# Routing per batch inside the output projection, with Wo merged during attention, in a fused cross-attention and mixture-of-experts kernel

**Trace summary.** The page is one execution under the profiler, slowest core; times in us unless marked ns, Lnnn a source line. Parts: engine busy times, 40 slices in busy tenths (PEclk is TensorE's granted clock), DMA queues, the critical chain, the costliest instruction groups (busy, mean ns, idle before and its releaser), DMA issues. The chain is left out here.

```text
span 1859.6 us, 29535 instructions
## 1 busy us (share of the span) xinstructions
PE 1637.0 (88%) x11205; PEld 1464.5 (79%) x11206; DVE 1013.3 (54%) x2261; ACT 786.7 (42%) x1797; POOL 654.6 (35%) x690
## 2 busy tenths in 40 slices
PE   4799999999999999999999996896089999999980
PEld 1799998998999999999989995675067788888760
DVE  4667677677777677677687664755111111111115
ACT  2365665655556556556556554323011111111110
POOL 3122223223232332233232322121756625625506
PEclk8799999999999999999999998897589999999995
DMA  6740010010010010100100001871543323223019
GB/s 228 237 143 9 9 41 9 9 44 9 7 44 9 12 38 9 34 19 9 41 9 9 9 9 43 271 194 56 154 172 146 126 108 141 107 73 141 34 56 300
DMA packets 78213, 144.90 MB, mean 78 GB/s; under 512 B 8496, under 2 KB 46016, under 8 KB 78064
## 3 DMA queue, kind: packets, MB, share of 16 engines
q1 hardware_dynamic: 65566, 98.27, 16.9%
q0 software_dynamic: 10944, 43.05, 6.7%
q10 hardware_dynamic: 1586, 2.01, 0.4%
HBM read 93.50 MB, written 46.14 MB: 75 GB/s over the span
## 5 line engine op out<-in xcount | busy, mean ns | idle before, releaser
L1585 PE MATMUL ps_h<-w,x_slotsT 128*128 128x512 f32 x1152 | 275.3, 398 | 11.9 <-POOL w L1486 10.2
L558 POOL TENSOR_TENSOR prob<-ipa_exp,rsum 112x8 f32<-112x8 f32 x128 | 25.9, 202 | 721.8 <-DVE rsum L719 721.8
L694 DVE TENSOR_TENSOR pT_l<-ps_ring,pT_h 125x448 fp32r<-125x448 f32 x384 | 237.7, 620 | 68.6 <-ACT pT_h L611 67.9
L1585 PEld LDWEIGHTS ps_h<-w,x_slotsT 128*128 128x128 f32 x1152 | 217.8, 191 | 57.7 <-issue 10.9
L800 PE MATMUL ps_ring<-ident,prob 112*125 112x112 f32 x1536 | 228.6, 272 | 4.5 <-POOL prob L562 4.5
L562 POOL TENSOR_SCALAR prob<-prob,rsum 112x746 f32<-112x746 f32 x256 | 227.5, 902 | 0.0
L623 ACT ACTIVATE prob<-ps_s,nmax 112x746 f32<-112x746 f32 x256 | 226.0, 885 | 0.0
L800 PEld LDWEIGHTS ps_ring<-ident,prob 112*125 112x125 f32 x1536 | 208.1, 190 | 7.3 <-issue 6.5
L611 ACT CAST pT_h<-ps_ring 125x448 fp32r<-125x448 f32 x384 | 206.7, 539 | 13.5 <-PE ps_ring L800 4.9
L809 PE MATMUL ps_ring<-pT_h,V 125*128 125x224 f32 x768 | 181.4, 282 | 24.3 <-DVE pT_l L694 23.1
L809 PEld LDWEIGHTS ps_ring<-pT_h,V 125*128 125x128 f32 x768 | 148.9, 194 | 40.7 <-DVE pT_l L694 38.9
(11 more groups left out here) (206 smaller groups left out, 3306.4 us busy)
## 6 DMA issues: line engine op xcount, KB each, us to landing
stage<-in_L_ffn_c_fc POOLq DMA_DIRECT2D x6, 3072.0 KB, 11.5
slots_scratch<-zero SPq DMA_DIRECT2D x1, 15104.0 KB, 46.6
stage<-in_L_ffn_c_proj POOLq DMA_DIRECT2D x6, 1536.0 KB, 7.5
x_slots<-slots_scratch SPq DMA_DIRECT2D x34, 256.0 KB, 2.7
slots_scratch<-y SPq DMA_DIRECT2D x32, 256.0 KB, 2.0
oT_scratch<-oT SPq DMA_DIRECT2D x64, 112.0 KB, 2.3
o_raw<-oT_scratch SPq DMA_DIRECT2D x8, 896.0 KB, 10.0
stage<-in_L_ffn_c_fc SPq DMA_DIRECT2D x2, 3072.0 KB, 12.7
```

Source lines behind the costliest of these rows:

```text
L694: last = nc.vector.tensor_tensor(pT[1][at], ps[0:KC, 0:4 * TQ].rearrange("p (c n) -> p c n", c=4), pT[0][at].bitcast(F32), ALU.subtract)
L1585: mm = nc.tensor.matmul(ps_h[:, j], xT[:, a, c], W1[buf][:, m, c, j * 512:(j + 1) * 512], start=(n == 0), stop=(n == 3 * XC - 1))
```

**Old kernel.**

| what | us |
|---|---|
| median of three runs | 1862.15 |
| the profiled execution's own time | 1861.21 |
| its span | 1859.6 |
| last matmul of attention issued at | 1149.57 |
| first transpose of o_down (Wo's merge) | 1159.96 |
| last product of batch 0 in the projection | 1183.55 |
| first product of batch 1 | 1185.00 |
| last gate group (x16 matmuls) of the projection begins | 1281.40 |
| first indirect DMA of the routing, and how long it took | 1298.49, 10.64 |
| last indirect DMA of the routing | 1346.57 |
| first transpose of the experts | 1354.14 |

**Task.**

```python
# x = layernorm(x); LoRA terms of rank 32 are added to each projection
q_in = x @ Wq + lora(x);  k_in = org_ctx @ Wk + lora(org_ctx);  v_in = org_ctx @ Wv + lora(org_ctx)
out = attention(q_in, k_in, v_in) + attention(q_in, ipa_ctx @ Wk_ipa, ipa_ctx @ Wv_ipa)   # ipa_ctx: last 4 rows
x = x0 + out @ Wo + bo + out @ o_down @ o_up * (alpha / RANK)
xf = layernorm(x).reshape(1792, 512)
scores = softmax(xf @ w_gate)                       # 8 experts
weights, idx = top_k(scores, 2)
h = expert_rows(xf, idx) @ c_fc[e]                  # 512 x 1536
a, g = split(h); y = (silu(a) * g) @ c_proj[e]      # 768 x 512
x = x + sum over the 2 experts of weights * y
```

**Change tried.**

- Wo is loaded, merged with its LoRA term and split in attention's last batch: ten more items in its schedule (two transposes of o_down, eight LoRA products), with their copies on ScalarE and VectorE. The first attention output needed by the projection is loaded and split there too.
- The projection routes batch after batch: VectorE chooses the experts of a batch and places its rows while TensorE goes on with the next batches; GpSimd scatters the rows of batch b - 2 in the round of batch b. The last batch is handled as two groups of one tile. For this each expert has a fixed region of 14 blocks of 128 rows in the slots, which grow from 59 blocks to 115; a table tells the experts' loads and stores which block a step is.
- The slots are cleared in eight parts, one per batch of attention, in packets of 512 bytes where they had 1,024.
- Expert 0's weights are split in the projection by GpSimd alone, one piece of six per batch, and the load of expert 1's follows the last piece.
- The normed rows stay in a ring of six tiles; they were copied to a buffer of all 16 tiles.
- The softmax of the gate moves to the start of experts.
- In prepare, the roundings of up that GpSimd did are done by ScalarE, the loads of the first context and x are issued from another queue, and the products of the image tokens come some pieces later.

The diff, cut to its core:

```diff
-ROOM = MAXSTEPS + KMAX + 1
+BLOCKS = MAXSTEPS + 3
+ROOM = E * KMAX + 3
+XNS = 6
+XRS = 3
...
-            pool.wait_ge(up_loaded, 3 * 16)
-            for n, j in enumerate((0, 2)):
-                for r in range(2):
-                    nc.gpsimd.tensor_scalar(up3[r * RANK:(r + 1) * RANK, j], up[:, j], 1.0, 1.0, ALU.mult, ALU.mult).then_inc(up_rounded, 1)
-                    pool.wait_ge(up_rounded, 2 * n + r + 1)
...
+            def up_highs(j):
+                for r in range(2):
+                    last = nc.scalar.copy(up3[r * RANK:(r + 1) * RANK, j], up[:, j])
+                last.then_inc(up_high, 1)
...
+                if i == first_q + 2:
+                    up_highs(2)
...
+        late = (lambda items: [(w, 0) for w in items]) if last else (lambda items: [])
+        lora = [("w", c) for c in range(OC)]
...
-        made.append(now(out(PAIRS - 3) + turn(u, 0) + query(PAIRS - 1) + turn(u, 1)) + then(ctx[0:2]) + now(turn(u, 2)) + then(ctx[2:4]))
+        made.append(now(out(PAIRS - 3) + turn(u, 0) + query(PAIRS - 1) + turn(u, 1)) + then(ctx[0:2]) + late([("d", 0)])
+                    + now(turn(u, 2)) + then(ctx[2:4]) + late([("d", 1)]))
         u += 1
-        made.append(then(ctx[4:6] + v0[:1]) + now(turn(u, 0)) + then(key(0, 0)) + now(turn(u, 1)) + then(key(0, 1)) + now(turn(u, 2)) + then(xs))
+        made.append(then(ctx[4:6] + v0[:1]) + now(turn(u, 0)) + then(key(0, 0)) + late(lora[0:1]) + now(turn(u, 1))
+                    + then(key(0, 1)) + late(lora[1:2]) + now(turn(u, 2)) + then(xs) + late(lora[2:4]))
         u += 1
-        made.append(now(out(PAIRS - 2) + turn(u, 0)) + then(query(0)) + now(turn(u, 1)) + then(v0[1:2]) + now(turn(u, 2)))
+        made.append(now(out(PAIRS - 2) + turn(u, 0)) + then(query(0)) + late(lora[4:5]) + now(turn(u, 1)) + then(v0[1:2])
+                    + late(lora[5:6]) + now(turn(u, 2)) + late(lora[6:8]))
         u += 1
         made.append(then(v0[2:4]) + now(turn(u, 0)) + then(key(1, 0)) + now(turn(u, 1)) + then(key(1, 1)) + now(turn(u, 2))
                     + then(v0[4:6]) + now(out(PAIRS - 1)))
...
+def project(nc, dram, const):
...
+            load_x(0)
...
+            for i in range(2):
+                sp.wait_ge(out_stored[i], 16 * B * PAIRS // 2 + 16)
+            load_o(1)
+            for b in range(1, XRS):
+                load_x(b)
+            for dst, src in expert_weights(dram, stage, 0):
+                sp.dma_start(dst, src).then_inc(w0_loaded, 16)
+            for b in range(B):
+                if b + 2 < B:
+                    sp.wait_ge(projected, b * QT + QT)
+                    load_o(b + 2)
+                sp.wait_ge(x2_done, b * QT + QT)
+                sp.dma_start(dram["x2"][b], xr[b % XRS]).then_inc(x2_stored[b % XRS], 16)
+                if b >= 1 and b - 1 + XRS < B:
+                    sp.wait_ge(xn_done, b * QT)
+                    sp.wait_ge(x2_stored[(b - 1) % XRS], 16 * ((b - 1) // XRS + 1))
+                    load_x(b - 1 + XRS)
+            sp.wait_ge(w0_split, PIECES)
+            for dst, src in expert_weights(dram, stage, 1):
+                sp.dma_start(dst, src).then_inc(w1_loaded, 16)
...
+            def scatter(g):
+
+                pool.wait_ge(pos_ready, g + 1)
+                for T in groups[g]:
+                    for j in range(2):
+                        nc.gpsimd.indirect_dma_start(out=dram["slots"], out_offset=bass.IndirectOffsetOnAxis(ap=pos[:, j, T:T + 1], axis=0),
+                                                     in_=xn[T % XNS], in_offset=None).then_inc(scattered[T % XNS], 16)
+
+            def weights_split(c):
+
+                high = weight_piece(w1, w2, 0, c)
+                pool.wait_ge(w0_loaded, 2 * 16)
+                nc.gpsimd.tensor_scalar(high, stage[:, c], 1.0, 1.0, ALU.mult, ALU.mult).then_inc(w0_high, 1)
+                pool.wait_ge(w0_high, c + 1)
+                nc.gpsimd.tensor_tensor(weight_piece(w1, w2, 1, c), stage[:, c], high.bitcast(F32), ALU.subtract).then_inc(w0_split, 1)
+
+            pool.wait_ge(late_loaded, 2 * 16)
+            add_bias(0)
+            for b in range(B):
+                if b + 1 < B:
+                    add_bias(b + 1)
+                if b >= 2:
+                    scatter(b - 2)
+                    weights_split(b - 2)
+            for g in range(B - 2, len(groups)):
+                scatter(g)
...
+            def choose(g):
+
+                t0, t1 = groups[g][0], groups[g][-1] + 1
+                n = t1 - t0
+                dve.wait_ge(gated, t1)
+                nc.vector.tensor_copy(logits[:, t0:t1], ps_l[:, g % 2, 0:n * E].rearrange("p (n e) -> p n e", e=E)).then_inc(logits_done, 1)
+                dve.wait_ge(logits_done, g + 1)
+                for i, T in enumerate(groups[g]):
+                    last = nc.vector.max(top[:, T], logits[:, T])
+                step(last)
+                for i, T in enumerate(groups[g]):
+                    last = nc.vector.max_index(idx[:, i], top[:, T], logits[:, T])
+                step(last)
+                step(nc.vector.tensor_copy(idxf[:, 0:n], idx[:, 0:n, 0:2]))
+                for j in range(2):
+                    last = nc.vector.tensor_tensor(hot[:, g % 3, j, 0:n], iota[:].rearrange("p (o e) -> p o e", o=1).to_broadcast((TQ, n, E)),
+                                                   idxf[:, 0:n, j].rearrange("p (n o) -> p n o", o=1).to_broadcast((TQ, n, E)), ALU.is_equal)
+                step(last)
+                pair = both[:, g % 2]
+                step(nc.vector.tensor_tensor(pair[:, 0:n], hot[:, g % 3, 0, 0:n], hot[:, g % 3, 1, 0:n], ALU.add))
+                last = nc.vector.tensor_copy(ahead[:, g % 2, 1], pair[:, 0])
+                if n == 2:
+                    last = nc.vector.tensor_tensor(ahead[:, g % 2, 2], pair[:, 0], pair[:, 1], ALU.add)
+                last.then_inc(both_ready, 1)
+
+            def place(g):
+
+                t0, t1 = groups[g][0], groups[g][-1] + 1
+                n = t1 - t0
+                dve.wait_ge(ranked, g + 1)
+                nc.vector.tensor_tensor(base[:, (g + 1) % 2], ps_r[:, n * E:(n + 1) * E], base[:, g % 2], ALU.add)
+                step(nc.vector.tensor_tensor(slot[:, 0:n], ps_r[:, 0:n * E].rearrange("p (n e) -> p n e", e=E),
+                                             base[:, g % 2].rearrange("p (o e) -> p o e", o=1).to_broadcast((TQ, n, E)), ALU.add))
+                dve.sem_inc(ranks_read, 1)
+                for j in range(2):
+                    last = nc.vector.tensor_tensor(picked[:, j, 0:n], hot[:, g % 3, j, 0:n], slot[:, 0:n], ALU.mult)
+                step(last)
+                step(nc.vector.tensor_reduce(posf[:, :, 0:n], picked[:, :, 0:n], AX.X, ALU.add))
+                nc.vector.tensor_copy(pos[:, :, t0:t1], posf[:, :, 0:n]).then_inc(pos_ready, 1)
...
+            for b in range(B - 1):
+                low(b + 1, 0)
+                if b >= 2:
+                    choose(b - 2)
+                low(b + 1, 1)
+                residual(b * QT)
+                if b >= 2:
+                    place(b - 2)
+                residual(b * QT + 1)
+                norm(b)
+            choose(B - 3)
+            residual(NT - 2)
+            norm(B - 1)
+            place(B - 3)
+            residual(NT - 1)
+            norm(B)
+            choose(B - 2)
+            choose(B - 1)
+            place(B - 2)
+            choose(B)
+            place(B - 1)
+            place(B)
+            step_table()
+
...
+            for b in range(B):
+                multiply(b * QT)
+                if b >= 2:
+                    rank(b - 2)
+                if b >= 1:
+                    turn(b - 1)
+                multiply(b * QT + 1)
+                if b + 1 == B:
+                    turn(b)
+                if b == 1:
+                    pe.wait_ge(late_loaded, 2 * 16)
+                if b >= 1:
+                    gate(b - 1)
+            gate(B - 1)
+            turn(B)
+            rank(B - 2)
+            gate(B)
+            rank(B - 1)
+            rank(B)
...
-                rows = dram["slots"].rearrange("(p s) (h d) -> p (s h) d", p=P, h=2)
-                sp.dma_start(rows, zero[:].rearrange("p (o d) -> p o d", o=1).to_broadcast((P, ROOM * STEP // P * 2, D // 2))).then_inc(zeroed, 16)
+
+            def clear_slots(b):
+
+                rows = dram["slots"].rearrange("(p s) (h d) -> p (s h) d", p=P, h=4)[:, 4 * ZEROS[b]:4 * ZEROS[b + 1]]
+                sp.dma_start(rows, zero[:].rearrange("p (o d) -> p o d", o=1).to_broadcast((P, 4 * (ZEROS[b + 1] - ZEROS[b]), D // 4))).then_inc(zeroed, 16)
...
+                    if s == 1 and last:
+                        sp.wait_ge(item_ready, item_no(b, place[last]["q", 1]) + 1)
+                        load_small()
+                    if s == 3:
+                        clear_slots(b)
+                    if s == 5 and last:
+                        sp.wait_ge(item_ready, item_no(b, place[last]["k", PAIRS - 1, 1]) + 1)
```

(119 more changed lines are left out.)

820 lines of the change are left out of this document (341 added, 479 removed).

**Estimate beforehand.** The prediction saw two holes in TensorE's work, at Wo's merge and the routing behind the projection. Experts' first transpose 51 us earlier, plus some 3 us less waiting for splits, gave 54 us: 1808 us, between 1786 and 1833 us.

**Effect.** The kernel now needs 1.7% less time.

The kernel after takes 1830.97 us, the median of 4 runs (1829.98 to 1833.53), beside 1862.3 us before (4 runs); the ratio is 0.9834 with a 95% interval of 0.9816 to 0.9852, 31 us less. The profiled execution took 1829.98 us, its span is 1828.4 us.

What follows compares the result with a forecast made beforehand.

Steps and rivals of the forecast that it cites:

- 14.5 us per round of the projection: Projection's batches after batch 0: each 14.5 us, from 13.9 us, as VectorE gets more work and TensorE waits in order for choose.
- VectorE's 4 us more: Projection: the routing gives VectorE about 4 us more work per batch.
- GpSimd's 12.9 us: Projection: GpSimd's 4 scatters, 2 bias sums and one split per batch, 5.0 + 2.9 + 5.0 us, just inside the round.
- TensorE's 13.9: Projection before the change: the seven batches after batch 0 took 13.9 us each, bound by TensorE.
- the tail: Behind the projection: last two groups' choosing and placing, 8 scatters, the table, 20 us; 7 us more until the first transpose.
- The 5 us: Projection: 5 us, once, for an attention output whose load queues behind expert 0's weights.
- Wo's merge: Attention's end: 3 us later with the merge's items; block switch 2 us, batch 0 14 us, ending about 1169, not 1184 us.
- the first scatter's 10.64 us: Projection: the first scatter takes 10.64 us, which puts GpSimd behind.
- the experts: Experts: expert 1's weights come earlier, taking some 3 us off TensorE's 10.2 us wait for GpSimd's splits.
- The strongest way to the other side: Projection rounds GpSimd-bound at 20 us beside busy VectorE, clearing delays attention's stores: 1875 us; slower overall given 0.04.

**Why the prediction held its range, and which of its steps missed.**

The forecast was 1808 us with a range of 1786 to 1833 us; the kernel took 1830.97 us. The direction was right and the range held, but near the upper bound, and by luck: two misses of opposite sign met. With its first loads issued by ScalarE again, which takes out the gain that the forecast did not name, the changed kernel took 1853.07 us, 20 us above the range.

**The main causes of the measured outcome.** The changed kernel is 31 us faster. By the moments of the two traces, 16.1 us of it come from prepare, where ScalarE no longer issues seven loads: in the kernel before, with nothing changed but that, the time fell by 13.8 us (1862.68 to 1848.86) and attention began 14.0 us earlier, and putting the issues back into the changed kernel cost 22.1 us. The last 2 us of the 16.1 are within what repeats: with the same prepare, attention began at 73.4 to 75.9 us. 9.7 us come from the merge of Wo with its LoRA term, now done inside attention. Only 8.4 us come from the routing per batch, because it won 46.4 us behind the projection and gave back 38.0 us inside it. The 9.7 and the 8.4 are differences of moments in the two traces; no run undid these parts alone. Measured against the kernel before with its loads moved they are 13.3 and 8.2 us.

**Left out: the queue of the first loads.** The sum had no term for prepare. The row that priced it was in the trace before: ScalarE idle for 18.81 us by its own issuing, TensorE waiting 10.7 us for VectorE. This miss was worth 14 to 16 us in favour of the kernel.

**Missed: 14.5 us per round of the projection.** The prediction added up work: VectorE's 4 us more, and GpSimd's 12.9 us, just inside TensorE's 13.9 (itself a little high: in the kernel before, from one batch's gate products to the next, a round took 13.5 us, 1196.98 to 1210.46 us). That sum was not where the time went (GpSimd was busy for 54.2 of the 98 us from 1185 to 1283 us, VectorE for 57.1); the order was not followed through. Counted between the rank products (the small matmuls that number the tokens of a batch), the five rounds took 19.6 us on average, four of them 20.0 to 21.0 us.

The first cause is a late load in an in-order queue. Attention's output has two buffers split in place, so a load starts only when a batch is projected and lands 5.4 us later. VectorE's low part of it waits for the load, the choosing of the experts waits behind the low part, and TensorE waits for the rank: 18.7 us in four waits inside the rounds (and 3.5 us in the tail). Each of the four was followed by 24 products that took 6.8 to 7.1 us in place of 5.8 us, at the lower clock of 1.2 GHz at first (a granted 0.51 at 1224 to 1226 us). With the choosing moved ahead of the low part the kernel took 1819.45 us and a round 16.9 us; with the load in two halves, the first earlier, it took 1823.95 us and a round 17.3 us.

The second cause, hidden as long as the first stands, is that GpSimd's split of expert 0's weights holds up VectorE's norm: two tensor_scalar took up to 6.09 us beside the split and 1.0 us without it. Taking the split out of the rounds gave nothing by itself (19.9 us a round), and with the choosing first as well a round took 13.84 us and the kernel 1814.28 us. A part of the first waits is of the same kind: the choosing took 3.8 us where its steps met GpSimd's bias sum and 1.8 us where they met nothing, and that part was not tested alone.

The second cause is what the Trainium skill states in "SBUF — State Buffer", section "SBUF: two separate sides": VectorE in some of its modes and GpSimd take one port pair as an exclusive lock, and whoever starts first keeps it for the whole instruction. The traces agree for the second tensor_scalar of the 6.09 us: it began at 1214.1 us, behind the start of GpSimd's subtraction at 1214.02 us, and ended at 1217.86 us, behind its end at 1217.57 us. The first does not fit as simply: it is recorded from 1211.77 us, ahead of GpSimd's rounding at 1212.44 us, and ended 0.3 us behind the rounding's end at 1213.94 us. An indirect DMA of GpSimd was under way when it began (1211.49 to 1212.42 us); whether it was that one which held the ports was not tested.

From batch 0's end to the last product the forecast said 106.5 us; it took 132.1 us. Of the 25.6 us of this miss the five rounds make 25.4 us (97.9 beside five times 14.5). The 5 us that the forecast put down once, for an attention output that queues behind expert 0's weights, took 7.5 us: ScalarE waited until 1171.59 us for the load issued at 1158.16 us, TensorE then waited 3.3 us for ScalarE at 1174 us, and the products behind that wait took 4.2 us longer at the lower clock (a granted 0.64 from 1170 to 1180 us).

**Nearly met: Wo's merge.** The forecast had attention end 3 us later and batch 0 end 16 us behind it (2 us for the change of block, 14 us for batch 0's products). Counted from the first reciprocal, attention's last matmul ended after 1068.6 us, beside 1060.3 us in the kernel before and 1063.6 us in the kernel before with its loads moved: 5 to 8 us later, more than thought. From there to batch 0's last product it took 16.1 us, where it had taken 34.1 us. The 16.1 us hold 3.1 us in which TensorE's first product waited for GpSimd's constants (`memset`s at the start of the block), which the forecast didn't name.

**Met: the tail.** 27 us were forecast from the last product to the experts' first transpose, and 29.7 us were measured, beside 76.1 us before.

**Missed, of no weight: the first scatter's 10.64 us.** It took 1.06 us after the change, at 1188.31 us, and GpSimd was not behind: it waited 30.4 us in all for VectorE's positions. In the kernel before with the loads moved it was 10.64 us again. Why the first indirect DMA is cheap in the changed kernel wasn't found.

**Half met: the experts.** Their wait for GpSimd's splits fell from 10.2 to 7.4 us, the 3 us that were forecast, but the stage and the combination as a whole took 505.5 us before and 508.5 us after. As they took 508.0 us in the kernel before with its loads moved, neither a gain nor a loss of this size is shown.

**The strongest way to the other side.** The forecast named rounds bound by a slow GpSimd at 20 us, and attention's stores delayed by the doubled clearing, for 1875 us. The rounds had the right length and the wrong reason: the split ran at its old speed (3,491 ns beside 3,490), and it was VectorE that slowed down beside it. The clearing cost little: attention with the merge in it took, from first to last reciprocal, 1053.9 us beside 1049.6 and 1052.7 us in the two traces of the kernel before, 1 to 4 us over eight batches.

**What to carry to other kernels.**

When work is put into a pipeline's rounds, adding it up per engine isn't enough: write down, for each in-order queue, what the instruction ahead of the new one waits for. Here the choosing of the experts, 1.8 us of VectorE's work and independent of the load, stood behind an operand whose load took 5.4 us from a buffer freed late, and four of five rounds became 6 to 7 us longer than the 13.8 us they took without waits. Put the independent work first, or start the load earlier (both were run); one buffer more would do the latter, but wasn't run. Then look again for what the shorter rounds bring together: here it was the split and the norm. And a transfer issued by an engine that also computes can be dear while much is queued ahead of it: seven issues held ScalarE up for 18.8 us at the start of this kernel, and moving them to an otherwise idle engine was worth nearly half of the whole change.

**What the runs showed of the hardware beyond expectation.**

- VectorE's tensor_scalar of 112x512 (SBUF to SBUF, f32) took 544 ns with GpSimd doing no split, 1.2 to 1.4 us on average with one split per round, and 1,949 and 3,251 ns on average (for two of its tiles) once the rounds were so short that the split met most of it. Even tiny operations were caught: a cast of 112x4 took 1.11 us at 1222.97 us, when GpSimd's bias sum began at 1222.80 us, and 0.17 us at 1236.60 us with the choosing first, when no GpSimd operation ran.
- A wait of 4.1 us in an otherwise full TensorE was followed by a low granted clock for about 5 us (0.51 already at the end of the wait, 0.50 from 1226 to 1230 us, 0.79 from 1230 to 1232 us). The rank products and transposes behind it took 2.18 us, beside 1.06 us in the round without a wait, and 24 products 7.07 in place of 5.78 us: the wait cost 2.4 us more than itself.
- The issue of six loads, 1.1 MB in all, took 16.53 us on ScalarE's queue and 16.77 us (for five of them) on SyncE's while the DMA engines were 0.95 and 0.99 busy. But a single load of 0.9 MB was issued in 0.37 us at 1158.16 us, with the DMA share at 1.04, and the store behind it took 5.57 us at 1159.85 us. So busy DMA engines alone don't make an issue slow; it seems to last when much is queued ahead of it already, on either queue. No run tested this by itself.
